# Key biases as differences to one end of the clipped positions, 256 or 384 columns, stored shifted by row and read straight

**Trace summary.** How to read it: one execution, slowest core, us unless ns; L and a number is a source line. 1 busy time by engine, 2 the same in 40 slices (tenths; PEclk the granted TensorE clock), 3 DMA queues, 4 the chain that set the end, 5 groups by cost and what they waited for, 6 DMA issues and landing times. The chain is left out here.

```text
span 1762.1 us, 51947 instructions
## 1 busy us (share of the span) xinstructions
PE 1433.9 (81%) x17336; PEld 1100.7 (62%) x17336; DVE 1195.0 (68%) x3140; ACT 920.9 (52%) x1750; POOL 991.1 (56%) x1092
## 2 busy tenths in 40 slices
PE   5000344489999999999999999999999989597996
PEld 3000131167878788777888787778788767473566
DVE  1699965367777777777777777677777767364543
ACT  0000254157777777676777777676777634222330
POOL 7746222046677766776676766667676668401220
PEclk9999855579999999999999999999999999655777
DMA  2100068989899999999998989899999831210006
GB/s 50 36 1 1 6 155 287 362 286 324 274 323 288 331 286 311 290 295 301 291 324 275 330 271 329 270 307 296 300 308 305 286 87 31 48 49 8 1 0 188
DMA packets 269451, 374.88 MB, mean 213 GB/s; under 512 B 28316, under 2 KB 213668, under 8 KB 264542
## 3 DMA queue, kind: packets, MB, share of 16 engines
q1 hardware_dynamic: 267234, 371.19, 65.5%
q0 software_dynamic: 2048, 1.18, 0.5%
HBM read 175.00 MB, written 197.22 MB: 211 GB/s over the span
## 5 line engine op out<-in xcount | busy, mean ns | idle before, releaser
L1017 POOL TENSOR_TENSOR X<-X,mx 128x512 f32<-128x512 f32 x768 | 794.8, 1041 | 423.3 <-DVE mx L1146 422.9
L1078 ACT ACTIVATE UK<-UP 128x512 f32<-128x512 f32 (+1 forms) x688 | 375.4, 546 | 299.0 <-PE UP L1169 297.1
L1084 ACT ACTIVATE PT<-TU 128x512 f32<-128x512 f32 x768 | 457.9, 596 | 65.8 <-PE TU L1206 62.6
L1206 PE MATMUL TU<-ident,X 128*128 128x128 f32 x3072 | 467.0, 274 | 2.9 <-POOL X L1017 1.6
L1206 PEld LDWEIGHTS TU<-ident,X 128*128 128x128 f32 x3072 | 379.5, 141 | 48.7 <-POOL X L1017 10.4
L1108 DVE TENSOR_TENSOR XQ<-BI,XQ 128x512 f32<-128x512 f32 x480 | 331.9, 691 | 79.4 <-PE BI L1181 41.7
L1146 DVE CUSTOM_DVE_ANT_1 X<-SC,XQ 128x512 f32<-128x512 f32 x384 | 262.6, 685 | 134.4 <-PE SC L1197 123.0
L1146 DVE CUSTOM_DVE_ANT_0 X<-SC,XQ 128x512 f32<-128x512 f32 x384 | 260.4, 684 | 97.9 <-PE SC L1197 94.0
L1181 PE MATMUL BI<-FX,TT 96*128 96x64 bf16 (+1 forms) x4608 | 302.0, 220 | 29.3 <-DVE XQ L1108 25.9
L1197 PE MATMUL SC<-FX,gB 96*128 96x256 bf16 (+2 forms) x1536 | 303.8, 279 | 12.1 <-DMA gB<-gD_scratch 8.4
L1181 PEld LDWEIGHTS BI<-FX,TT 96*128 96x128 bf16 x4608 | 239.4, 107 | 94.8 <-DVE XQ L1108 72.2
(11 more groups left out here) (227 smaller groups left out, 1153.0 us busy)
## 6 DMA issues: line engine op xcount, KB each, us to landing
ubD_scratch<-UK SPq DMA_DIRECT2D x192, 512.0 KB, 6.0
ubD_scratch<-UK SPq DMA_DIRECT2D x192, 384.0 KB, 6.2
XQ<-ubD_scratch SPq DMA_DIRECT2D x192, 384.0 KB, 6.3
XQ<-ubD_scratch SPq DMA_DIRECT2D x192, 256.0 KB, 5.0
gB<-gD_scratch SPq DMA_DIRECT2D x96, 192.0 KB
gB<-gD_scratch SPq DMA_DIRECT2D x96, 128.0 KB
gD_scratch<-gparts SPq DMA_DIRECT2D x48, 192.0 KB, 2.9
gB<-gD_scratch SPq DMA_DIRECT2D x96, 64.0 KB
```

The costliest lines, as they stand in the source:

```text
L1017: pool.tensor_tensor(X[:, s % XR, :], X[:, s % XR, :], mx[:, s % XR:s % XR + 1].to_broadcast([P, S]), ALU.subtract).then_inc(s_sh, 1)
L1078: act.activation(UK[:, v // UG % UR, v % UG, cols], UP[:, cols], ACT.Copy).then_inc(s_uc, 1)
L1084: act.activation(PT[:, u % PR, :], TU[:, u % TB_, :], ACT.Exp, scale=SCALE).then_inc(s_ex, 1)
L1206: mm = pe.transpose(TU[:, u % TB_, jb * P:(jb + 1) * P], X[:, u % XR, jb * P:(jb + 1) * P], ident[:])
```

**Old kernel.**

| | us |
|---|---|
| Time, median of 3 runs | 1752.8 (1746.8 to 1757.9) |
| Profiled execution, its own time | 1763.68 |
| Span of its trace | 1762.1 |
| PE / VectorE / ScalarE / GpSimd busy | 1433.9 / 1195.0 / 920.9 / 991.1 |
| DMA queue of the loads and stores (q1), share of 16 engines' span | 65.5% |
| HBM read / written | 175.00 / 197.22 MB |
| Key-bias matmul UP, x688 | 244.8 |
| Copy UK from UP, x688 | 375.4 |

**Reference program.**

```python
ids = jnp.clip(pos[:, None] - pos[None, :], -(MAX_LEN - 1), MAX_LEN - 1) + (MAX_LEN - 1)
pos_k = (rel_table @ Wpk + bpk)[ids].reshape(Sx, Sx, H, D)
pos_q = (rel_table @ Wpq + bpq)[ids].reshape(Sx, Sx, H, D)
scores = jnp.einsum('bhid,bhjd->bhij', q, k)
scores = scores + jnp.einsum('bhid,ijhd->bhij', q, pos_k)
scores = scores + jnp.einsum('ijhd,bhjd->bhij', pos_q, k)
scores = scores / math.sqrt(D * 3.0)
attn = jax.nn.softmax(scores, axis=-1)
out = jnp.einsum('bhij,bhjd->bhid', attn, v)
```

**Modification.** The key bias is kept as its difference to the value at one end of the clipped positions: to the last position for the first two blocks of query rows, to the first for the other two. The value at the end itself moves into the near blocks' weights on the other side of the product (HI_NEAR, LO_NEAR in place of MID). At the far side of the band the difference is zero, so the UP matmul covers 256 columns at the ends and 384 in the middle. Rows are written to ubD with a pitch of 513 elements and read with a pitch of 512; before, the write had 512 and the read 511. One block of 128 columns of each unit in ubD, which the rows only partly reach, is set to zero once, during the embedding. The key tables become two bands of 384 columns, so TK has 768 columns per head instead of 516.

```diff
@@ -34,10 +34,12 @@
 UC = 512
+BAND = 3 * P
+KT = 2 * BAND
 UG = 2
...
 EPS_LN, EPS_L2 = 1e-5, 1e-6
-HI, MID, LO = range(3)
+HI, HI_NEAR, LO_NEAR, LO = range(4)
@@ -216,12 +218,14 @@
         WB = sb("WB", [96, 2, KC, HC, NF])
-        K3 = sb("K3", [96, KC, 3, NF])
-        KB = sb("KB", [96, KC, HC, 3, NF])
+        K3 = sb("K3", [96, KC, 2, NF])
+        KB = sb("KB", [96, KC, HC, 2, NF])
         LQ = sb("LQ", [96, KC, 2, NF])
-        TB = sb("TB", [48, KC, 2, TAB])
-        TR = sb("TR", [48, KC, 2, TAB])
-        TP_ = sb("TP", [48, 3, KC, 2, TAB], BF16)
+        TB = sb("TB", [48, KC, KT + TAB])
+        TR = sb("TR", [48, KC, KT + TAB])
+        TP_ = sb("TP", [48, 3, KC, KT + TAB], BF16)
+        ends = sb("ends", [48, KC, 2])
+        zero = sb("zero", [P, P])
         GW = sb("GW", [NF, GN])
@@ -312,6 +317,7 @@
+            dve.memset(zero[:], 0.0).then_inc(s_zero, 1)
             dve.wait_ge(s_w, 16 * NW)
@@ -335,12 +341,10 @@
             for m in range(KC):
-                for t in range(3):
-                    step(dve.tensor_copy(K3[:, m, t, :], WT[:, 1, m, :]))
...
-                for t, r in ((HI, 0), (LO, NR - 1)):
-                    step(dve.tensor_tensor(K3[:, m, t, 7:8], K3[:, m, t, 7:8], RT[:, 0, m, r:r + 1], ALU.add))
-                for t in range(3):
+                for e, r in ((0, 0), (1, NR - 1)):
+                    step(dve.tensor_copy(K3[:, m, e, :], WT[:, 1, m, :]))
+                    step(dve.tensor_tensor(K3[:, m, e, 7:8], K3[:, m, e, 7:8], RT[:, 0, m, r:r + 1], ALU.add))
+                for t in range(2):
                     step(dve.tensor_tensor(
@@ -349,16 +353,24 @@
             dve.wait_ge(s_tab, 3)
-            for k in range(2):
-                for m in range(KC):
-                    src = pbank[0:48, 3 + 2 * k + m, 0:NR]
-                    step(dve.tensor_copy(TB[:, m, k, 130:130 + NR], src))
-                    step(dve.tensor_copy(TB[:, m, k, 0:130], src[:, 0:1].to_broadcast([48, 130])))
-                    step(dve.tensor_copy(TB[:, m, k, 385:TAB], src[:, NR - 1:NR].to_broadcast([48, TAB - 385])))
...
-            for k, t0 in enumerate((MID, HI)):
+            for m in range(KC):
+                src = pbank[0:48, 3 + m, 0:NR]
+                low, high = TB[:, m, 0:BAND], TB[:, m, BAND:KT]
+                step(dve.tensor_copy(ends[:, m, 0:1], src[:, 0:1]))
+                step(dve.tensor_copy(ends[:, m, 1:2], src[:, NR - 1:NR]))
+                step(dve.tensor_scalar(low[:, P:P + NR], src, ends[:, m, 1:2], None, ALU.subtract))
+                step(dve.tensor_copy(low[:, P + NR:], low[:, P + NR - 1:P + NR]))
+                step(dve.tensor_copy(low[:, 0:P], low[:, P:P + 1].to_broadcast([48, P])))
+                step(dve.tensor_scalar(high[:, 0:NR], src, ends[:, m, 0:1], None, ALU.subtract))
+                step(dve.tensor_copy(high[:, NR:], high[:, NR - 1:NR].to_broadcast([48, BAND - NR])))
+                src, query = pbank[0:48, 5 + m, 0:NR], TB[:, m, KT:]
+                step(dve.tensor_copy(query[:, 130:130 + NR], src))
+                step(dve.tensor_copy(query[:, 0:130], src[:, 0:1].to_broadcast([48, 130])))
+                step(dve.tensor_copy(query[:, 385:TAB], src[:, NR - 1:NR].to_broadcast([48, TAB - 385])))
...
+            for k, t0 in enumerate((LO_NEAR, HI)):
                 step(dve.tensor_copy(GW[:, k * 192:(k + 1) * 192].rearrange("p (h f t) -> p h f t", h=H, f=NF),
-                                     pbank[0:NF, 0, 0:288].rearrange("p (h t f) -> p h f t", h=H, t=3)[
+                                     pbank[0:NF, 0, 0:384].rearrange("p (h t f) -> p h f t", h=H, t=4)[
                                          :, :, :, t0:t0 + 2]))
@@ -501,13 +513,18 @@
+            sp.wait_ge(s_zero, 1)
+            for ib in range(IB):
+                at = 2 * P if ib < IB // 2 else 0
+                sp.dma_start(dram["ubD"][ib].rearrange("a k p c -> p (a k) c")[:, :, at:at + P],
+                             zero[:, None, :].to_broadcast([P, B, P])).then_inc(s_zd, 16)
             sp.wait_ge(s_tv, TV["tables"])
             for m in range(KC):
-                sp.dma_start(dram["tabD"][m * 48:(m + 1) * 48], TP_[:, :, m]).then_inc(s_td, 16)
+                sp.dma_start(dram["tabD"][m * 48:(m + 1) * 48], TP_[:, :, m, KT:]).then_inc(s_td, 16)
                 for part in range(3):
                     sp.dma_start(dram["tabK"][part].rearrange("f h c -> h f c")[m * HC:(m + 1) * HC],
-                                 TP_[:, part, m, 0]).then_inc(s_td, 16)
-            sp.dma_start(dram["tabD"][96:104], TP_[40:48, :, KC - 1]).then_inc(s_td, 16)
+                                 TP_[:, part, m, 0:KT]).then_inc(s_td, 16)
+            sp.dma_start(dram["tabD"][96:104], TP_[40:48, :, KC - 1, KT:]).then_inc(s_td, 16)
@@ -579,13 +597,13 @@
             for m in range(KC):
-                for t in range(3):
-                    out = pbank[0:NF, 0, 0:288].rearrange("p (h t f) -> p h t f", h=H, t=3)[
+                for t, e, near in ((HI, 0, False), (HI_NEAR, 0, True), (LO_NEAR, 1, True), (LO, 1, False)):
+                    out = pbank[0:NF, 0, 0:384].rearrange("p (h t f) -> p h t f", h=H, t=4)[
                         :, m * HC:(m + 1) * HC, t, :]
-                    pe.matmul(out, WT[:, 0, m, :], KB[:, m, :, t, :], start=True, stop=(t == MID),
+                    pe.matmul(out, WT[:, 0, m, :], KB[:, m, :, e, :], start=True, stop=near,
                               skip_group_check=True)
-                    if t != MID:
-                        pe.matmul(out, LQ[:, m, 0 if t == HI else 1, :], WB[:, 1, m], start=False, stop=True,
+                    if not near:
+                        pe.matmul(out, LQ[:, m, e, :], WB[:, 1, m], start=False, stop=True,
                                   skip_group_check=True)
@@ -776,7 +794,7 @@
         XQ = sb("XQ", [P, 2 * B * BP + 2 * P])
-        UK = sb("UK", [P, UR, UG, UC])
+        UK = sb("UK", [P, UR, UG, BAND])
         X = sb("X", [P, XR, S])
@@ -785,7 +803,7 @@
         TU = ctx.enter_context(nc.psum_tensor("TU", [P, TB_, S], F32))
-        UP = ctx.enter_context(nc.psum_tensor("UP", [P, UC], F32))
+        UP = ctx.enter_context(nc.psum_tensor("UP", [P, S], F32))
         BI = ctx.enter_context(nc.psum_tensor("BI", [P, S], F32))
@@ -883,7 +901,7 @@
-            return slice(P if ib == 0 else 0, UC - P if ib == IB - 1 else UC)
+            return slice(0, 2 * P if ib in (0, IB - 1) else BAND)
@@ -899,8 +917,10 @@
                 cols = columns(ib)
-                sp.dma_start(dram["ubD"][ib, k].rearrange("k p c -> p k c")[:, :, cols],
-                             UK[:, g % UR, :, cols]).then_inc(s_uw[g % UR], 16)
+                at = bass.AP(tensor=dram["ubD"].tensor,
+                             offset=(ib * (UB // UG) + k) * UG * P * UC + (1 - P if ib == 1 else 1),
+                             ap=[[UC + 1, P], [P * UC, UG], [1, cols.stop]])
+                sp.dma_start(at, UK[:, g % UR, :, cols]).then_inc(s_uw[g % UR], 16)
@@ -908,8 +928,8 @@
                 at = bass.AP(tensor=dram["ubD"].tensor,
-                             offset=(ib * (UB // UG) + k) * UG * P * UC + P - 1 + rel * P,
-                             ap=[[UC - 1, P], [P * UC, UG], [1, w]])
+                             offset=(ib * (UB // UG) + k) * UG * P * UC + rel * P,
+                             ap=[[UC, P], [P * UC, UG], [1, w]])
                 o, k0 = home(ib) - PAIR[ib // 2], k * UG % 4
@@ -1164,10 +1184,10 @@
                 cols = columns(ib)
-                n = cols.stop - cols.start
+                c0 = (P, 0, BAND, BAND)[ib]
                 at = b * S + ib * P
                 return pe.matmul(out[:, cols], FX[0:KF, at:at + P],
-                                 TK[:, bass.ds(h, 1), cols.start + 2:cols.stop + 2].rearrange("k a c -> k (a c)"), start=True, stop=True)
+                                 TK[:, bass.ds(h, 1), c0:c0 + cols.stop].rearrange("k a c -> k (a c)"), start=True, stop=True)
@@ -1190,12 +1210,13 @@
                 near = beside(ib)
-                runs = [(MID, near[0], near[-1] + 1), (HI, 0, near[0]), (LO, near[-1] + 1, IB)]
+                close = LO_NEAR if ib < IB // 2 else HI_NEAR
+                runs = [(close, near[0], near[-1] + 1), (HI, 0, near[0]), (LO, near[-1] + 1, IB)]
                 for t, j0, j1 in runs:
                     if j0 < j1:
-                        slot = t - (MID if ib < IB // 2 else HI)
+                        slot = t - (LO_NEAR if ib < IB // 2 else HI)
                         mm = pe.matmul(SC[:, bank(s), j0 * P:j1 * P], gB[:, ib % 2, slot, b * P:(b + 1) * P],
-                                       FX[0:KF, b * S + j0 * P:b * S + j1 * P], start=(t == MID), stop=True,
+                                       FX[0:KF, b * S + j0 * P:b * S + j1 * P], start=(t == close), stop=True,
                                        skip_group_check=True)
```

(12 more changed lines are left out.)

**Forecast.** The prediction took TensorE to bound the loop over heads and bytes the first head's stretch. Its terms summed as 1752.8 - 38 (loop) - 13 (first head) + 4 (added work) = 1706 us, 8 times in 10 between 1688 and 1730.

**After the run.** Change in run time: -1.3%.

The changed kernel takes 1728.26 us (median of 4 runs, 1713.94 to 1728.8), the kernel before 1755.35 us beside it (1746.8 to 1765.48): a ratio of 0.9865 on record, 95% interval 0.982 to 0.991 (the two medians alone give 0.985). The prediction was 1706 us. The profiled execution took 1728.0 us, its span is 1726.2 us (1762.1 before); reads from DRAM hardly change (175.00 to 175.59 MB), writes fall from 197.22 to 150.91 MB.

A forecast was written before the change was run, and what follows sets the result against it.

The forecast's parts named there:

- TensorE waits for nobody: Loop over heads: TensorE, busy 196.96 of 200 us, sets the time, so its shorter matmuls count in full.
- 55 ns per unit: Loop over heads: each key-bias matmul (a unit) loses 128 columns, 51 to 58 ns; 688 units give 38 us.
- the copies are off the path: Loop over heads: ScalarE's copies shrink too, but were given no gain; ScalarE is busy 141 of 200 us.
- 5.2 MB less at 333 GB/s: First head's biases: 40 writes lose 128 KB each, 16 us at that rate, taken as 13.
- Shifted writes could take twice the time per byte: Rival, loop stores: DMA share 1.11, TensorE waits, kernel near 1880 us; slower by over 1% given 0.05.
- 4 us for the zeros, the wider tables and a larger TK: Added early work: 4 MB of zeros, wider tables on VectorE, half as much again for TK; 4 us allowed.

**Why the prediction was wrong.**

The side was right, the size was not: 1706 us forecast, 1728.26 measured, a gain of 1.35% (by the ratio on record) in place of 2.7%. The measured time lies inside the range given, 1688 to 1730, but at its end. The main cause of the gain is the loop over heads, which takes 996.9 us where it took 1031.1: 17.9 of these 34.2 us come from the narrower matmul alone, 6.0 from ScalarE's narrower copies, 10.3 from the smaller stores. Everything else nearly cancels (-1.7 us in the trace).

The sum was 38 us for the loop and 13 for the first head, less 4 for what is added: 47 us. In the traces the loop gave 34.2, the first head 6.1, and what is added cost 7.8: 32.5 us. The code behind the loop, which the change leaves alone, took 3.4 us less, which is luck: over all the traced kernels it took 340 to 365 us. So the traces differ by 35.9 us and the medians by 27; the profiled execution of the kernel before (1763.68 us) lies at the upper end of its runs. Where the terms failed:

1. **TensorE waits for nobody, so 55 ns per unit are real, 38 us in the loop; the copies are off the path.** The matmul itself lost 53 and 56 ns, as forecast, and the loop fell by 34.2 us, close, but in part by luck. With the matmul alone put back to its old width 17.9 us return; with ScalarE's copy out of it put back too, another 6.0; the last 10.3 us lie, by elimination, in the stores, which the sum put at nothing in the loop. With fewer bytes in them another load (gB, the other factor of the score matmul) lands before TensorE needs it: 6.4 us of waits before, 1.8 with the stores alone narrow, and two falls of the granted clock gone. That bytes are all of the 10.3 us is argued from those rows. A TensorE busy 98% of the time is not a TensorE that nobody holds: in the changed kernel its weight loads wait 62.3 us over the loop for VectorE's additions, 0.2 us each, while its matmuls wait for them 0.2 us in all. Such waits lie beneath the matmul before, and matmuls that are 37.3 us shorter in sum uncover them.

2. **Where the rest of the matmul's 37.3 us went.** The narrower matmul comes sooner to the query biases, whose single PSUM bank VectorE must first empty. The weight loads' wait for that addition rises from 26.9 us (wide) to 62.3 us (narrow). With the addition cut from 0.69 to 0.425 us the wait is gone, and the narrow loop falls to 980.7 us, the wide one from 1014.8 to 989.1. So the addition holds both (or a VectorE with less to do helps both; no run tells the two apart). How much of the missing 19.4 us it took isn't settled: with it short, the narrow loop waits 20.8 us for gB instead.

3. **5.2 MB less at 333 GB/s, so 13 us for the first head's stretch.** It was 6.1 us. This is the term most mis-sized, and two things were wrong in it. A mean rate was used as a price, as if every microsecond of the stretch were bytes: with the shift left on the read the same 5.2 MB gave 9.9 us (83.8 to 73.9), at most 1.9 us per MB in place of 3.0. And the sum put the shift of the writes at nothing: it took 3.8 us of the 9.9 back (77.7 instead of 73.9). Leaving out another 4.7 MB with the same rows, the writes shifted, gave 6.1 us, 1.3 us per MB. The DMA engines show that bytes are not their whole work: with 29.84 MB before and 24.63 after, in 19802 packets both times, their busy share was 1.01 and 0.98, and the rate fell from 355 to 320 GB/s. What else fills the stretch was not taken apart; ScalarE's copies wait in it for earlier stores to land, 43.3 us before and 42.4 after, and TensorE makes the query biases there at the half clock (0.50).

4. **Shifted writes could take twice the time per byte, 1880 us**, the way to the other side. They didn't, by far: with the shift on the read the whole took 1721.98 us, the loop 995.1 instead of 996.9.

5. **4 us for the zeros, the wider tables and a larger TK** (the key tables in SBUF). It was 7.8 us: 5.4 from TK, whose load now delays the first stores of gD (with TK loaded for 8 of 12 heads the stretch of gD falls from 51.7 to 44.8 us; with the zeros moved and the whole TK it keeps 50.4), and 2.4 in the embedding. The zeros are innocent: with them written after the gather the embedding still took 238.7 us, and where they go out (40 to 50 us, DMA share 1.06) each gather takes its usual 0.94 us. The gather's own instructions show what does it. GpSimd in the kernel before, while VectorE splits the tables into bf16 parts (52.69 to 61.12 us):
```profile
52.90 1.84 POOL L283 DMA_INDIRECT angle<-qparams_in,ids  x1 [0.30 <-issue]
55.05 2.59 POOL L283 DMA_INDIRECT angle<-qparams_in,ids  x1 [0.30 <-issue]
57.94 3.29 POOL L283 DMA_INDIRECT angle<-qparams_in,ids  x1 [0.30 <-issue]
```
and in the changed one, with tables of 2568 columns instead of 2064 (54.68 to 64.94 us):
```profile
54.31 1.98 POOL L288 DMA_INDIRECT angle<-qparams_in,ids  x1 [0.30 <-issue]
56.60 4.08 POOL L288 DMA_INDIRECT angle<-qparams_in,ids  x1 [0.30 <-issue]
60.98 4.08 POOL L288 DMA_INDIRECT angle<-qparams_in,ids  x1 [0.30 <-issue]
```
Most other gathers take 0.94 us; these three took 7.72 us before and 10.14 after, 2.4 us more, which is the whole delay (238.1 after 235.7 us to gparts; with the same embedding other runs came at 237.2 to 238.7). The Trainium skill ("GPSIMD Engine Reference", "Specifications") says that GpSimd's way to SBUF is shared with VectorE and contended by VectorE's instructions in a two-port mode or with two inputs in SBUF. The trace agrees, with 0.94 against 4.08 us beside VectorE's casts and subtractions.

**What to carry to other kernels.**

An engine that is busy 98% of the time still has partners that stand just behind it: before a shorter matmul is booked in full, read how long the weight loads wait for other engines. Here half of the matmul's 37.3 us did not arrive, and such a wait rose by 35.4 us. Price bytes by what a changed byte moves (1.3 us per MB here, at most 1.9 with aligned writes), not by the mean rate of the stretch (3.0), and look for what an enlarged load stands in front of in its queue. Time a change by stretches between marked instructions where whole times vary by more than the effect.

**What was not expected of the hardware.**

Indirect gathers of GpSimd stretched from 0.94 to 4.08 us while VectorE subtracted and cast in SBUF. In the first head's stretch 24.63 in place of 29.84 MB, in the same 19802 packets, left the DMA engines about as busy (0.98 after 1.01). Six waits of TensorE for one load, of 1.7 to 3.8 us, came with windows of 10 us at a mean clock of 0.82 to 0.84 (a seventh, of 1.7 us, did not), so a late load can cost its wait and something after it. The stretch behind the loop's last key bias, code that the change leaves alone, took 340 us at a mean clock of 0.81 and 365 us at 0.76. And a DRAM row written at a 4-byte shift landed later (5.8 us for 384 KB) than the same row written aligned (5.0 us), while the reads, shifted in its place, landed no later (5.1 us, against 5.9 unshifted beside the shifted writes).
